# Who computes the second layer norm behind an attention softmax: four moves in a fused adaLN block

### Which function is being tuned?

```python
h = layernorm(x) * (1 + ca) + sa                 # x: (2, 1024, 256) float32
x = x + ga * attention(h, w_qkv, w_o)            # 16 heads of 128, scores (1024 x 1024) a head
h = layernorm(x) * (1 + cb) + sb                 # the second layer norm
x = x + gb * ffn(h)                              # silu(gate) * up, hidden 704, then down
...
scores = q @ k.T / sqrt(128)
probs = softmax(scores, axis=-1)
values = einsum('bhqk,bhkd->bhkd', probs, v)     # column sums of probs scale the rows of v
```

### What does the change do?

- ScalarE computes mean (negated) and sum of squared differences of tiles 0 to 3 with two accumulating passes a tile: tile 0 after step 27, tile 1 after step 29 of the last pair, tiles 2 and 3 after its last exponential, ahead of the Silu table load. VectorE only turns the sums into variances.
- Of tiles 4 to 7, VectorE adds two residuals before the first FFN block, GpSimd the other two between head-output additions.
- VectorE's statistics of tiles 4 to 7 move from behind the fourth product of the first block to behind the first, their normalisation from behind the fifth to behind the third; two additions of head outputs move from the first and second to the second and fourth. GpSimd's `rstd` moves accordingly. TensorE transposes the second block one tile earlier inside the down product.
- Five of the six matmuls of the second remaining head output are issued in softmax steps 25 to 29 of the last pair.

```diff
@@ -215,6 +215,7 @@
         siluc_done, scbc_done, mod_mm, gate_mm, gate_read, mod_done = (sem(n) for n in (
             "siluc_done", "scbc_done", "mod_mm", "gate_mm", "gate_read", "mod_done"))
         gates_done = sem("gates_done")
+        mean_done, square_done = sem("mean_done"), sem("square_done")
         stats_done, rstd_done, xn_done = sem("stats_done"), sem("rstd_done"), sem("xn_done")
         xnT_mm, hT_raw, hT_hi, hT_lo = sem("xnT_mm"), sem("hT_raw"), sem("hT_hi"), sem("hT_lo")
         wqk_hi, wqk_lo, wo_hi, wo_lo = sem("wqk_hi"), sem("wqk_lo"), sem("wo_hi"), sem("wo_lo")
@@ -280,8 +281,10 @@
 
         GUARD_AT = (4, 6, 8, 10)
 
+        YLAST1_AT = STEPS - QT + 1
         RESID_AT = {max(STEPS - QT + 2 * i, t + 1): i for t in range(STEPS)
                     for phase, i in y_scales(t, True) if phase and i < TB}
+        TSUM_AT = {STEPS - 5: 0, STEPS - 3: 1}
         assert len(RESID_AT) == TB and max(RESID_AT) < STEPS
 
         def gu_bank(n, half):
@@ -422,7 +425,7 @@
                 pool.wait_ge(y_added, (y_count(PAIRS - 1, 1) + t + 1) * 2)
                 nc.gpsimd.tensor_tensor(attn[:, t, :], attn[:, t, :], gates[:, 0, 0, :], ALU.mult)\
                   .then_inc(pool_chain, 1)
-                pool.wait_ge(pool_chain, 3 + t + 1)
+                pool.wait_ge(pool_chain, 3 + (t if t < TB else t - 2) + 1)
                 nc.gpsimd.tensor_tensor(x[:, t, :], x[:, t, :], attn[:, t, :], ALU.add).then_inc(resid_done, 1)
 
             def rstd_block(m, n):
@@ -479,10 +482,14 @@
             with pool.Fori(1, PAIRS - 1) as p:
                 pair(p, False, False)
             pair(PAIRS - 1, False, True)
+            rstd_block(1, 0)
             y_add(y_count(PAIRS, 0) - 1, QT - 1, 0)
-            rstd_block(1, 0)
             for i in range(YP):
+                if i == 2:
+                    residual(TB + 2)
+                    residual(TB + 3)
                 y_add(y_count(PAIRS, 0) + i, i, 1)
+            rstd_block(1, 1)
 
             for n in range(NB * HK):
                 k = n % HK
@@ -490,8 +497,6 @@
                     pool.wait_ge(act_hi, n + 1)
                     nc.gpsimd.tensor_tensor(actl[:, k, :], act32[:, n % 2, :], f32(acth[:, k, :]),
                                             ALU.subtract).then_inc(act_lo, 1)
-                    if n == TB - 1:
-                        rstd_block(1, 1)
                 elif n // HK + 2 < NB:
                     rstd_block(1, n // HK + 2)
 
@@ -574,6 +579,19 @@
                     tile = misc[:, i * P:(i + 1) * P]
                     last = nc.scalar.activation(tile, tile, ACT.Copy, accum_out=colsum[:, unit, at:at + 1])
                 last.then_inc(sums_done, 1)
+
+            def tile_sums(t):
+
+                act.wait_ge(resid_done, t + 1)
+                if t == 0:
+                    act.wait_ge(proj_lo, PAIRS * 4 * UNITS - 4)
+                if t >= 2:
+                    act.wait_ge(square_done, t - 1)
+                nc.scalar.activation(praw[:, t % 2, 0:D], x[:, t, :], ACT.Copy, scale=-1.0 / D,
+                                     accum_out=mv[:, t, 0:1]).then_inc(mean_done, 1)
+                act.wait_ge(mean_done, t + 1)
+                nc.scalar.activation(praw[:, t % 2, D:2 * D], x[:, t, :], ACT.Square, bias=mv[:, t, 0:1],
+                                     accum_out=mv[:, t, 1:2]).then_inc(square_done, 1)
 
             def pair(p, first, last):
                 for t in range(STEPS):
@@ -636,11 +654,15 @@
                     nc.scalar.activation(prob[:, t % 4, :], score[t % 2][:, :, :], ACT.Exp,
                                          bias=nmax[:, t % 4:t % 4 + 1], scale=1.0,
                                          accum_out=zsum[:, t % 4:t % 4 + 1]).then_inc(exp_done, 1)
+                    if last and t in TSUM_AT:
+                        tile_sums(TSUM_AT[t])
 
             pair(0, True, False)
             with act.Fori(1, PAIRS - 1) as p:
                 pair(p, False, False)
             pair(PAIRS - 1, False, True)
+            for t in range(len(TSUM_AT), TB):
+                tile_sums(t)
             nc.scalar.activation(silu_set[:, :], siluc[:, 0, 0:1], ACT.Silu)
             y_scale(y_count(PAIRS, 0) - 1, QT - 1, 0, None)
             for i in range(YP):
@@ -909,6 +931,9 @@
                         transpose_xn(0, 3, (1,))
                     if first and t in GATE_AT:
                         gate_rows(GATE_AT.index(t))
+                    if last and 0 <= t - YLAST1_AT < YM - 1:
+                        run_y(y_count(PAIRS, 0), 1, t - YLAST1_AT, 1, ylast[1],
+                              (proj_read, PAIRS * 4 * UNITS))
                     if first and t in FFN_OF:
                         run_ffn_transposes(FFN_OF[t])
                     if qt == CSTEP + 1 and not (first and j == 0):
@@ -972,7 +997,7 @@
             n = y_count(PAIRS, 0)
 
 
-            after = [(y_scaled, n - 1), (proj_read, PAIRS * 4 * UNITS), (exp_done, PAIRS * STEPS - 1),
+            after = [(y_scaled, n - 1), None, (exp_done, PAIRS * STEPS - 1),
                      (exp_done, PAIRS * STEPS - 1), (y_scaled, n), (y_scaled, n + 1),
                      (y_scaled, n + 2), (y_direct, 1)]
             for i in range(QT):
@@ -982,7 +1007,7 @@
                     run_sums(PAIRS - 1, UNITS - 1, 1, bank=four[3])
                 if i == YP + 2:
                     transpose_xn(1, 0)
-                for m in range(YM):
+                for m in range(YM - 1 if i == 1 else 0, YM):
                     run_y(n, i, m, 1, ylast[i], after[i])
 
             gate_up(0, (0,), True)
@@ -993,7 +1018,7 @@
                 gate_up(nb, range(HK) if nb else range(1, HK))
                 if 0 < nb < NB - 1:
                     transpose_xn(1, nb + 1)
-                run_down(nb, None if nb else TB // 2)
+                run_down(nb, None if nb else 1)
 
 
         @block.vector
@@ -1032,7 +1057,8 @@
                 for t in range(TB):
                     tt = n * TB + t
                     nc.vector.tensor_scalar(xn_of(m, n)[:, t, :], x[:, tt, :], mv[:, tt, 0:1],
-                                            rstd[:, tt:tt + 1], ALU.subtract, ALU.mult).then_inc(xn_done, 1)
+                                            rstd[:, tt:tt + 1], ALU.add if m and n == 0 else ALU.subtract,
+                                            ALU.mult).then_inc(xn_done, 1)
 
             def mod_out(m):
 
@@ -1120,6 +1146,12 @@
 
                 dve.wait_ge(resid_done, (n + 1) * TB)
                 statistics(n)
+
+            def variances2():
+
+                dve.wait_ge(square_done, TB)
+                nc.vector.tensor_scalar(mv[:, 0:TB, 1], mv[:, 0:TB, 1], 1.0 / D, EPS, ALU.mult, ALU.add)\
+                  .then_inc(stats_done, 1)
 
             def wvo_split(n, bank, lo, hi):
 
@@ -1234,7 +1266,7 @@
                 nc.vector.tensor_copy(hTh[:, c, 0:BANK], htmp[1][:, c, :]).then_inc(hT_hi, 1)
                 split_hT(1, 0, c)
 
-            statistics2(0)
+            variances2()
             sum_rows(0, misc[:, :])
             sum_rows(1, four[3])
             normalise(1, 0)
@@ -1244,20 +1276,20 @@
             first_hT(0)
             first_hT(1)
             add_y(YP + 1)
+            residual(TB)
+            residual(TB + 1)
             for nb in range(NB):
                 for k in range(HK):
                     ffn_mult(nb * HK + k)
                     if nb == 0:
-                        if k < 2:
-                            add_y(YP + 2 + k)
-                            residual(TB + k)
+                        if k == 0:
+                            statistics2(1)
+                        elif k == 1:
+                            add_y(YP + 2)
                         elif k == 2:
-                            residual(TB + 2)
-                            residual(TB + 3)
+                            normalise(1, 1)
                         elif k == 3:
-                            statistics2(1)
-                        elif k == 4:
-                            normalise(1, 1)
+                            add_y(YP + 3)
                     elif k == 2 and nb + 1 < NB:
                         normalise(1, nb + 1)
                     if nb and k in (0, 1, 3, 4):
```

### What does the profiler show before the change?

The page is one execution under the profiler, slowest core; times in us unless marked ns, Lnnn a source line. Parts: engine busy times, 40 slices in busy tenths (PEclk is TensorE's granted clock), DMA queues, the critical chain, the costliest instruction groups (busy, mean ns, idle before and its releaser), DMA issues. The chain is left out here.

```text
span 900.2 us, 13984 instructions
## 1 busy us (share of the span) xinstructions
PE 874.9 (97%) x4138; PEld 720.9 (80%) x4138; DVE 766.4 (85%) x1025; ACT 689.8 (77%) x1661; POOL 540.8 (60%) x460
## 2 busy tenths in 40 slices
PE   5999999999999999999999999999999999998998
PEld 5778888888888878788888888888888777778887
DVE  5899898888888988988898889888888998986755
ACT  3788888888888888888888887888888888733432
POOL 2566765765585657565747565755666584952222
PEclk9999999999999999999999999999999999999999
DMA  9010001000100001000100010001000000000001
GB/s 285 13 49 11 1 1 36 13 1 1 35 12 0 0 5 42 0 0 1 47 0 0 1 47 0 0 1 35 12 0 0 1 1 0 1 1 7 24 19 47
DMA packets 18568, 16.99 MB, mean 19 GB/s; under 512 B 3536, under 2 KB 17744, under 8 KB 18512
## 3 DMA queue, kind: packets, MB, share of 16 engines
q1 hardware_dynamic: 18512, 16.40, 6.0%
HBM read 14.30 MB, written 2.10 MB: 18 GB/s over the span
## 5 line engine op out<-in xcount | busy, mean ns | idle before, releaser
L778 PE MATMUL score<-qk 128*128 128x512 f32 x1536 | 402.4, 397 | 5.1 <-POOL qk L403 2.8
L1099 DVE TENSOR_REDUCE nmax<-score 128x1 f32<-128x1024 f32 x256 | 311.8, 1218 | 81.4 <-PE score L778 78.6
L778 PEld LDWEIGHTS score<-qk 128*128 128x128 f32 x1536 | 280.0, 188 | 68.7 <-ACT prob L636 7.8
L636 ACT ACTIVATE prob<-score,nmax 128x1024 f32<-128x1024 f32 x256 | 283.6, 1108 | 44.7 <-DVE nmax L1099 44.1
L1110 DVE SCALAR_TENSOR_TENSOR psumw<-prob,rz,psumw 128x1024 f32<-128x1024 f32 x224 | 314.6, 1405 | 0.2
L403 POOL TENSOR_TENSOR qk<-praw,qk 128x512 fp32r<-128x512 f32 x124 | 195.2, 1575 | 190.9 <-ACT qk L537 190.9
L415 POOL TENSOR_TENSOR attn<-attn,ysc 128x256 f32<-128x256 f32 x248 | 241.9, 978 | 63.2 <-ACT ysc L564 53.5
L534 ACT ACTIVATE praw<-proj 128x512 f32<-128x512 f32 x126 | 75.6, 600 | 63.9 <-PE proj L747 62.3
L564 ACT ACTIVATE ysc<-ybank,colsum 128x256 f32<-128x256 f32 x242 | 100.3, 468 | 14.1 <-POOL attn L415 7.9
L747 PE MATMUL proj<-hTh,wqkh 128*128 128x512 f32 x252 | 99.4, 394 | 0.2 <-ACT praw L534 0.2
L747 PE MATMUL proj<-hTh,wqkl 128*128 128x512 f32 x252 | 98.8, 392 | 0.0
(11 more groups left out here) (167 smaller groups left out, 1059.3 us busy)
## 6 DMA issues: line engine op xcount, KB each, us to landing
wraw<-in_L_attn_w_qkv SPq DMA_DIRECT2D x24, 256.0 KB, 3.0
x<-in_L_attn_x SPq DMA_DIRECT2D x4, 512.0 KB, 7.4
woraw<-in_L_attn_w_o SPq DMA_DIRECT2D x8, 256.0 KB, 2.7
out<-attn SPq DMA_DIRECT2D x16, 128.0 KB, 1.7
prob<-in_L_wmod SPq DMA_DIRECT2D x2, 512.0 KB, 6.4
wdraw<-in_L_ffn_wq_down SPq DMA_DIRECT2D x1, 704.0 KB, 4.6
attn<-in_L_ffn_wq_gate SPq DMA_DIRECT2D x1, 640.0 KB, 8.7
attn<-in_L_ffn_wq_up SPq DMA_DIRECT2D x1, 640.0 KB, 5.9
```

The costliest lines, as they stand in the source:

```text
L636: nc.scalar.activation(prob[:, t % 4, :], score[t % 2][:, :, :], ACT.Exp, bias=nmax[:, t % 4:t % 4 + 1], scale=1.0, accum_out=zsum[:, t % ...
L778: last = nc.tensor.matmul(score[buf][:, h, :], st[:, tile], mov[:, h * BANK:(h + 1) * BANK], start=n == 0, stop=n == 2)
L1099: nc.vector.tensor_reduce(nmax[:, t % 4:t % 4 + 1], score[t % 2][:, :, :], AX.XY, ALU.max, negate=True).then_inc(max_done, 1)
```

### How fast was the old version?

| | before |
|---|---|
| median of 3 runs | 901.4 us |
| profiled execution, its own time | 902.04 us |
| profiled execution, span | 900.2 us |
| TensorE busy | 874.9 us (97%) |
| VectorE busy | 766.4 us (85%) |
| ScalarE busy | 689.8 us (77%) |
| GpSimd busy | 540.8 us (60%) |
| mean granted TensorE clock | 0.998 of full speed |

### Faster or slower?

The edit hardly moved the run time (-0.2%).

The changed kernel took 899.22 us (median of 20 runs, 898.07 to 902.75) against 901.16 us before (20 runs), a ratio of 0.998 with a 95% interval of 0.9971 to 0.999. That is 1.9 us gained where 4.9 us were forecast, and within the 0.3% to which the forecast gave a chance of 0.14.

What follows compares the result with a forecast made beforehand. TensorE was taken to issue almost without a gap except where it waits for VectorE's second layer norm. Gains of 0.8 + 2.4 + 1.7 = 4.9 us were to reach the end: 896.6 us, between 894.8 and 899.8 us.

Steps and rivals of the forecast that it cites:

- 0.8 us to be gained right behind the softmax: Behind the softmax: statistics leave VectorE, so normalisation starts near 789.5 instead of 790.3 us; 0.8 us expected.
- Sums on ScalarE: Softmax end: four tiles at roughly 1.2 us each, two in idle slots, two ahead of the table load.
- The stall of 0.7 us: Behind the softmax: scaling pushed from 785.3 to near 788 us makes TensorE's fifth head output wait some 0.7 us.
- Five matmuls moved into the softmax: Five matmuls, 0.23 us apart, leave the stretch behind the softmax for gaps in the softmax, where VectorE sets the pace.
- Second block: Before the second block's transposes: normalisation done near 808 us, so TensorE's wait of 2.40 us goes.
- clock term: Behind the second block's wait: granted clock at half from 817.3 to 820.8 us costs 1.7 us, which should go too.
- The strongest way to the other side: Late scaling stalls TensorE over 2 us near 789, clock halves, sums delay softmax 2.5 us: 904.5 us; slower had 0.09.

### Why was the prediction wrong?

The main cause of the small gain is GpSimd. The change lets it add head outputs and residuals without a pause behind the softmax, while VectorE's normalisation and splitting are the critical path, and VectorE's SBUF-to-SBUF passes take up to 2.3 times as long in its company (0.42 to 0.96 us). With GpSimd's work there (five additions of head outputs, two residuals) cut to one column of 256 and the rest of these sums left out, in the same order and with the same waits, normalisation of the first block went from 3.16 to 1.37 us, two waits of TensorE (1.1 and 1.0 us) vanished, and the kernel took 896.63 us instead of 899.1 us: 2.7 us between the end of the softmax and the first down product.

- **Step that failed: 0.8 us to be gained right behind the softmax, as VectorE no longer computes the first block's statistics.** From the end of the softmax to the first down product the time grew by 1.05 us, from 24.17 to 25.22 us. The start was forecast well: normalisation at 789.5 us, measured 789.1 us. The forecast then kept the lengths of the old trace, 2.29 us for normalisation and those behind it. But those were lengths in a stretch where GpSimd slowed only the last two of the four normalising passes and paused from 794.0 to 795.7 us. The change gives GpSimd two residuals and brings its additions forward, and the forecast did not ask what ran beside them. Normalisation took 3.16 us, and of a start that was 1.08 us earlier (counted from the end of the softmax) only 0.2 us were left at the first gate product (8.88 against 9.11 us). There TensorE waited 1.05 us for a remainder, and the gain became a loss. Casts of 0.43 and 0.42 us took 0.83 and 0.96 us; the first remainder went from 0.69 to 1.11 us.

  The Trainium skill (SBUF — State Buffer, "Who interferes with whom") says that a VectorE pass in a two-port mode, or one with two SBUF inputs, contends with a GpSimd pass that reads SBUF for one shared pair of ports, and that the later one waits until the earlier has ended. The traces agree in kind: a normalising pass of 0.41 us alone took 0.81 to 0.88 us beside GpSimd, and passes with one input from SBUF and the other from PSUM took 0.99 us for two either way. They do not agree in size: with each waiting for the whole of the other, a pass of both would take 0.41 + 0.74 = 1.15 us (an estimate from their lengths alone), but four normalising passes took 3.16 us and six additions beside them 4.64 us, under 0.8 us for one of each.
- **Sums on ScalarE: right.** Two tiles behind the last exponential took 2.2 us (783.63 to 785.79 us), where 2.4 us were estimated. The softmax was not held up: it ended at 787.14 us against 787.25 us. With only the first block's statistics put back on VectorE the kernel took 899.88 us, and the stretch from the softmax to the first down product was 1.07 us longer. The stall of 0.7 us that the forecast gave TensorE's fifth head output did not come: scaling was done at 788.03 us, the output began at 788.09 us.
- **Five matmuls moved into the softmax: not measured by themselves.** No run put them back. The transposes that feed the column sums began 0.10 us behind the end of the softmax instead of 0.47 us, and VectorE's column sums wait for them, so up to 0.4 us of the earlier start may be theirs. TensorE now stands 0.55 us ahead of these transposes, where before it had no gap, so the full 5 x 0.23 us were not gained.
- **Second block: right in mechanism, 2.4 + 1.7 us forecast, 4.04 us measured between the two profiles.** Normalisation of the second block was done at 809.36 us, not near 808 us, still 4 us before TensorE needed it. The wait of 2.40 us is gone and the clock stays full.
- **Its clock term was mis-sized for the median.** The 1.7 us were read from one profile and counted for every run. Profiled again, the kernel before had the same wait once with and once without the half-speed stretch behind it; without it, the part from the first down product to the end took 87.34 us instead of 88.8 us, so the stretch costs 1.44 us by these profiles, and 37 of 57 runs lie at the lower mean clock. Where it is absent the second block gives 2.6 us. The changed kernel also has runs at the lower clock (5 of 31, at 901.8 to 902.8 us). So the medians differ by less, 1.9 us (20 runs each) or 2.3 us (11 against 26, none of the 11 at the lower clock), than the two profiles, 3.1 us; how much each of the two does is not separated. What lowers the clock in the five runs was not seen.
- **The strongest way to the other side**, a stall near 789 us from late scaling and softmax steps held up by the sums, did not happen. The loss came from GpSimd and VectorE working side by side, which the forecast had not priced.

### What carries over to other kernels?

Work moved to a helper engine to relieve the critical one can slow the critical one while both run: beside each moved instruction, look up what the other engine is doing in that time, and take durations from rows that have the same company. Moving GpSimd's two residuals 6 us later, with nothing else changed, brought the splitting back to its old length but gave only 0.5 us, as the contention and a wait reappeared behind it: the place to look for is one where neither engine is awaited. A clock dip seen in one profile is a chance, not a constant; before it is priced, look at the clocks of all runs.

### What did the runs show of the hardware?

- VectorE's column sums out of PSUM (0.69 and 0.68 us) and the pair of additions out of PSUM (0.99 us) kept their length beside GpSimd; tensor_scalar, cast and tensor_tensor from SBUF to SBUF did not (0.41 to 0.81-0.88, 0.43 to 0.83, 0.69 to 1.11 us). GpSimd's own pass of 0.74 us took 0.93 and 1.07 us beside the casts and remainders.
- The stretch from the first down product to the end is steady: 84.72 to 84.77 us in all five profiles of the changed kernel and its variants. Their spans, 894.0 to 898.5 us, differ by what lies ahead of it.
- The same idle time of TensorE, 2.40 to 2.42 us, was followed by a fall to 1.2 GHz in two profiles of one kernel and by none in a third.
